# Half of the attention masks on GpSimd, and all projection weights loaded at the start of the second FFN pass

**Profile.** How to read it: one execution, slowest core, us unless ns; L and a number is a source line. 1 busy time by engine, 2 the same in 40 slices (tenths; PEclk the granted TensorE clock), 3 DMA queues, 4 the chain that set the end, 5 groups by cost and what they waited for, 6 DMA issues and landing times.

```text
span 7039.3 us, 40669 instructions; the slowest of 8 cores (6937.3 to 7039.3 us)
## 1 busy us (share of the span) xinstructions
PE 3941.4 (56%) x12250; PEld 1287.0 (18%) x12250; DVE 1864.2 (26%) x2793; ACT 1748.0 (25%) x2061; POOL 426.4 (6%) x831
## 2 busy tenths in 40 slices
PE   0236366384145575765445454464451777774988
PEld 0111111121011121211111111111110222221333
DVE  4423221312533222113434434334342000000111
ACT  0123133152133242433223132232231111110000
POOL 1000000000000000000000000000000000010000
PEclk9655555655556656555655655655555878897899
DMA  3210201101200000000110101101104111213555
GB/s 81 55 53 11 74 21 32 56 5 58 87 15 15 22 3 22 3 22 10 52 45 18 56 17 47 57 12 50 52 11 99 45 39 43 58 48 81 131 139 132
DMA packets 398230, 330.12 MB, mean 47 GB/s; under 512 B 322592, under 2 KB 326192, under 8 KB 398016
## 3 DMA queue, kind: packets, MB, share of 16 engines
q1 hardware_dynamic: 318752, 109.10, 7.0%
q0 software_dynamic: 41824, 138.58, 5.9%
q10 hardware_dynamic: 37440, 79.84, 3.8%
HBM read 197.29 MB, written 92.54 MB: 41 GB/s over the span
## 4 chain that ended last, share of the span: by engine, by line
PE 39%; DMA 21%; DVE 19%; ACT 11%; issue 6%; POOL 2%; SPq 1%; DVEq 1%; ACTq 1%; POOLq 0%
PE ps L1015 11%; PE ps L986 9%; PE ps L1148 7%; PE ps L1219 5%; DMA arena<-W_fc 4%; DMA arena<-W_proj 4%; DMA arena<-recd 3%; PE ps L1072 2%; ACT arena L996 2%; DVE arena L1004 2%; ACT arena L1162 2%; ACT arena L1038 2%; DVE arena L1051 2%; ACT arena L1034 2%; DMA arena<-x 2%
## 5 line engine op out<-in xcount | busy, mean ns | idle before, releaser
L996 ACT ACTIVATE arena<-ps 128x1024 bf16<-128x1024 f32 x992 | 990.2, 1024 | 1106.6 <-PE ps L986 644.8
L1015 PE MATMUL ps<-arena 128*65 128x512 bf16 x1984 | 950.2, 631 | 290.4 <-DVE arena L1004 234.4
L986 PE MATMUL ps<-arena 64*128 64x512 bf16 x1984 | 938.0, 621 | 247.0 <-ACT arena L996 238.2
L1072 PE MATMUL ps<-arena 128*128 128x512 bf16 x1024 | 342.5, 511 | 738.4 <-DVE arena L1082 537.5
L1004 DVE TENSOR_TENSOR arena<-arena 128x1024 bf16<-128x1024 bf16 x608 | 416.8, 692 | 1237.0 <-ACT arena L996 1236.1
L856 PE MATMUL ps<-arena 128*128 128x512 bf16 x1024 | 342.1, 508 | 392.6 <-ACT arena L863 211.4
L1219 PE MATMUL ps<-arena 128*128 128x512 bf16 x2048 | 497.9, 406 | 112.6 <-DMA arena<-h2d 112.6
L1148 PE MATMUL ps<-arena 128*128 128x512 bf16 x2048 | 542.0, 413 | 0.0
L1015 PEld LDWEIGHTS ps<-arena 128*65 128x65 bf16 x1984 | 268.7, 161 | 957.4 <-issue 957.4
L986 PEld LDWEIGHTS ps<-arena 64*128 64x128 bf16 x1984 | 193.9, 121 | 940.8 <-issue 940.8
L1051 DVE TENSOR_TENSOR arena<-ps,arena 64x1024 bf16<-64x1024 f32 x128 | 155.8, 1217 | 745.4 <-DMA arena<-recd 738.4
(11 more groups left out here) (147 smaller groups left out, 2797.1 us busy)
## 6 DMA issues: line engine op xcount, KB each, us to landing
h2d<-arena POOLq DMA_DIRECT2D x128, 256.0 KB, 2.5
arena<-h2d SPq DMA_DIRECT2D x32, 1024.0 KB, 7.4
arena<-recd POOLq DMA_DIRECT2D x64, 256.0 KB, 3.6
arena<-W_fc POOLq DMA_DIRECT2D x32, 512.0 KB, 4.8
arena<-W_fc ACTq DMA_DIRECT2D x32, 512.0 KB
arena<-W_proj POOLq DMA_DIRECT2D x32, 512.0 KB, 4.4
arena<-W_proj ACTq DMA_DIRECT2D x32, 512.0 KB
arena<-x SPq DMA_DIRECT2D x32, 512.0 KB, 4.3
```

The source lines that it names most:

```text
L986: E("pe", lambda t, kc=kc, hh=hh, qmc=qmc: t.matmul(bank(hh), k1f[kb:kb + 64, mck, 128 * kc:128 * (kc + 1)], q1f[kb:kb + 64, qmc, :], star ...
L996: E("act", lambda s_, pr=pr, buf=buf: s_.activation(buf[pr][:].rearrange("p a b -> p (a b)"), ps[0:128, 1024 * pr:1024 * (pr + 1)], AF.Exp ...
L1015: t.matmul(ps[0:65, 2048 + 512 * hh:2048 + 512 * (hh + 1)], vb[:, 1040 * g + 65 * kc: 1040 * g + 65 * (kc + 1)], buf[hh // 2][:, hh % 2, : ...
L1072: E("pe", lambda t, mc=mc, half=half, tci=tci: t.matmul(bank(2 + half), attn_m[:, mc, 128 * tci:128 * (tci + 1)], wo_w[mc][:, 512 * half:5 ...
```

**Starting point.**

| | before |
|---|---|
| time, median of 2 | 7040.08 us |
| time of the profiled execution | 7040.92 us |
| its span, slowest core | 7039.3 us |
| spans of the 8 cores | 6937.3 to 7039.3 us |
| TensorE matmul busy | 3941.4 us (56%) |
| VectorE busy | 1864.2 us (26%) |
| ScalarE busy | 1748.0 us (25%) |
| GpSimd busy | 426.4 us (6%) |
| TensorE idle until the mask (L1004) was done | 234.4 us, 94 times |
| TensorE idle until `h2d` was loaded (L1219) | 112.6 us, 20 times |
| granted TensorE clock, 300 to 5450 us (mostly attention) | 0.56 to 0.58 |
| the same, 5450 to 6440 us and 6440 to 7039 us (mostly the passes) | 0.84 and 0.88 |

**Reference program.**

```python
xn = _layernorm(x, axis=-1)
# _L0_attn_ref(xn, ...)
x = hidden
x = x + global_latent_attn(rmsnorm(x, norm1_w), ...)  # causal = i >= j
x = x + local_gqa_attn(rmsnorm(x, norm2_w), ...)      # 0 <= i - j < 256
# both: 16 heads of 64, 4 key/value heads
scores = einsum('bhqd,bhkd->bhqk', q, k) / sqrt(64)
probs = softmax(where(mask, scores, -1e30)); out = probs @ v
# _L0_ffn_ref(xn, ...)
h = qat_lora_linear(xn, W_fc, b_fc, A_fc, B_fc)       # 1024 -> 4096
h = gelu(h)
h = qat_lora_linear(h, W_proj, b_proj, A_proj, B_proj) # 4096 -> 1024
# result
x = x + s * silu(h)
```

**Change tried.** The mask product of the second pair of heads of each key block goes to GpSimd; that of the first stays on VectorE. The first 9 of the 32 tiles of the transposed projection weights, which had places of their own and were loaded in the sixth of the 8 steps of the first pass, get places over `wfcT` like the others, and all 32 are loaded at the start of the second pass.

```diff
-    _wpj_off = [39936 + o for o in (12352, 13376, 14400, 15424, 16448)] +                [72768, 73792, 74816, 75840]
-    wpjT = [V(f"wpjT_{k}", _wpj_off[k], 1024, BF16, [128, 1024])
-            for k in range(9)] +            [V(f"wpjT_{k}", 1024 * k, 1024, BF16, [128, 1024])
-            for k in range(9, 32)]
+    wpjT = [V(f"wpjT_{k}", 1024 * k, 1024, BF16, [128, 1024]) for k in range(32)]
...
                         if mask is not None:
-                            E("dve", lambda v, pr=pr, mask=mask, buf=buf:
+                            E("dve" if pr == 0 else "pool",
+                              lambda v, pr=pr, mask=mask, buf=buf:
                               v.tensor_tensor(
                                   buf[pr][:], buf[pr][:],
                                   mask[:].unsqueeze(1).broadcast_to(
...
-                if gsp == 5:
-                    for fk_ in range(9):
-                        wpj_load(fk_)
...
-        def wpj_load(fk):
-            E("sd",
-              lambda e, fk=fk: e.dma_start(
-                  out=wpjT[fk][:], in_=wqpjd[:, 128 * fk:128 * (fk + 1)],
-                  transpose=True),
-              reads=[("wqpj", i) for i in range(32)] + [f"wpjT_{fk}"],
-              writes=[f"wpjT_{fk}"])
-
         def ffn_pass2():
             act_set_load(ACT_SILU_SET)
-            for fk in range(9, 32):
-                wpj_load(fk)
+            for fk in range(32):
+                E("sd",
+                  lambda e, fk=fk: e.dma_start(
+                      out=wpjT[fk][:], in_=wqpjd[:, 128 * fk:128 * (fk + 1)],
+                      transpose=True),
+                  reads=[("wqpj", i) for i in range(32)] + [f"wpjT_{fk}"],
+                  writes=[f"wpjT_{fk}"])
```

**Forecast.** TensorE was taken to set the pace of attention's loop, about 3.8 us a key block; group ends 83, odd blocks 55, starts 10 and loads 27 sum to 175 us slower, giving 7215 us, range 7120 to 7340.

**Outcome.** Run time went up by 3.0%.

The changed kernel takes 7219.94 us (median of 11 executions, 7193.75 to 7266.68), the kernel before 7011.48 us beside it (median of 10, 6980.98 to 7064.58). The ratio is 1.0301, with a 95% interval of 1.0266 to 1.0336: 211 us slower (0.0301 x 7011.48), 187 to 236. The profiled execution of the changed kernel took 7193.75 us; its slowest core spans 7192.1 us.

The account below looks back on a forecast made before the run.

Parts of the forecast that it names:

- the sum of 175 us: Whole kernel: 83 us at group ends, 55 in odd key blocks, 10 at group starts and 27 for the weight loads.
- The ends of the 64 groups: Attention, end of each group: nothing hides the GpSimd mask, 2.0 us against 0.69, so 64 x 1.3 = 83 us.
- The loop hides a mask in even blocks: Attention's steady loop: TensorE's matmuls take about 3.8 us a key block, and a mask hides behind them.
- The odd blocks: Attention, odd key blocks: second exponential waits 0.94 us, moved mask ends 0.6 us late, about 90 blocks, 55 us.
- The starts of groups: Attention, where groups of heads start: the moved masks add perhaps 10 us.
- freeing VectorE gives nothing: Attention: taking half of the 608 masks off VectorE gains no time, since it idles for the exponentials anyway.
- The cost of one mask: Attention: a 1024-element mask product on GpSimd takes about 2.0 us, estimated from shorter operations; VectorE takes 0.69 us.
- The loads: Between the two FFN passes: 9 more transposing weight loads at 3.0 us each, with TensorE idle, 27 us.

**Why the prediction was right, and where its sum was short.**

The forecast was 7215 us, 7120 to 7340, slower by over 2%: a mask on GpSimd was taken to cost about 2.0 us, hidden in the loop of attention but not where a group of heads ends, and the moved weight loads to lengthen the gap between the FFN passes. The kernel took 7219.94 us, 3.0% more than before (1.0301, 1.0266 to 1.0336). Against the 7040 us known at the time 7215 is 2.5%; the kernel before measured 7011.48 us beside it, so the sum of 175 us was short of the 211 us measured (187 to 236). That the two times lie 5 us apart is luck: a sum 36 us short was added to a time 29 us too long.

**The main cause.** GpSimd multiplies a 128x1024 mask in 2.11 us, VectorE in 0.69 us, and where nothing hides the difference TensorE stands idle for it. Its idle time before the value matmuls rose from 290.4 to 458.5 us, by 168.1 us. With the masks alone moved it rose by 169.0 us, and the kernel was 184 us slower (135 to 234); with the loads alone moved it was 43 us slower (8 to 78).

**The ends of the 64 groups, forecast as 64 x 1.3 = 83 us: right.** They were 64 x 1.46 = 93 us, since the idle time went from 1.33 to 2.79 us. The 10 us between are a rounding in the forecast: its own terms, 0.19 us fixed and 1.9 ns an element, give 2.1 us for a mask of 1024, not 2.0. A kernel with GpSimd's masks in the last block of each group only was 93 us slower (47 to 139).

**The loop hides a mask in even blocks: right.** With 152 masks on GpSimd, all in even key blocks, the idle time before the value matmuls was 287.7 us, no more than before. What counts for this idle time is where the slow operation lies, not how many there are.

**The odd blocks, forecast as about 90 x 0.6 = 55 us: right in mechanism, sized too small.** The count was 88 and the sum 75.7 us: 78 waits of about 0.95 us and ten of 0.3. The reason given held: the second exponential of an odd block waits 0.94 us for the first mask. That is no dependency of the data; it comes from a name that overlaps both buffers. With all links of this kind removed and the masks still on GpSimd, the 88 waits were gone, the idle time before the value matmuls was 101 us shorter, and the kernel was 1.3% slower than before, not 3.0%. Part of this gain has nothing to do with the masks: 64 us less idle time before the matmuls that project the queries, where the kernel before has the same false wait.

**The starts of groups, forecast as 10 us more: nothing.** At 30 starts the wait for VectorE's mask went from 148.9 to 135.3 us: one mask fewer stands in VectorE's queue behind the product with the inverted sums. The forecast had said that freeing VectorE gives nothing, which was off by these 14 us. At ten other starts, those of the first group of a span, a wait for GpSimd's mask is new, 12.8 us in all. Together that is 1 us less, and 93 + 76 - 1 makes the 168 us.

**The cost of one mask, estimated as 2.0 us from the shorter operations: right,** 2.11 us. The Trainium skill, "GPSIMD Engine Reference", section "Elementwise — side-by-side cycle accounting", gives about 2.6 cycles an element at 1.2 GHz for two inputs, measured there with 32-bit numbers; worked out for 1024 elements this is 2.2 us, an estimate, and the trace of the 16-bit masks lies 0.1 us below it.

**The loads, forecast as 9 x 3.0 = 27 us: right for the gap, and incomplete.** 32 loads took 99.87 us where 23 took 71.09, so 28.8 us more; the gap's median over the cores went from 74.3 to 105.0 us. What the forecast left out was the place that the loads came from. This program waits for DMAs in waves: one ends after every 12 DMAs of a queue, and a wait is rounded up to the next end. In the sixth step of the first pass, where the loads had been, they completed a wave, and TensorE's wait for the seventh step's inputs was rounded up to its end. Without them that wait goes up to the end of the eighth step's loads, 20 us. Ending the wave there by hand, with the loads still moved, brought the first pass from 865 back to 843 us and the waits from five to four. This term of 20 us was missing altogether.

The measured terms are then 168 us before the value matmuls, 31 in the gap and 20 in the first pass, 219 us in all, within the interval of 187 to 236. Against the forecast's 175 that is 10 more at the group ends, 21 in the odd blocks, 11 less at the starts, 4 more in the gap, and the 20 that it did not have. In the profiled executions the 20 us do not show as a difference of stage lengths, since most cores of the kernel before had a lower clock in that pass; they show in the waits, and between cores at the same clock.

**What stays open.** Attention that was not changed ended between 5452 and 5477 us in different kernels (medians of the cores), so effects in it below some 25 us are read from waits and not from this. Whether the masks in even blocks cost anything at all (0.9979 to 1.0068) is not settled: they left TensorE's waits for masks as they were, but attention ended at 5493 us with them. How the moved masks would compare on a kernel that never had the false links was not run either.

**What to carry to other kernels.**

Before an operation goes to a slower engine, find the places where its result is the last thing awaited: the drain of a pipelined loop, and iterations that already start late. 64 of 304 masks made half of the masks' cost, and 152 others added no idle time before the value matmuls. Where a wait between two buffers has no reason in the data, look at what else overlaps them before another engine is tried. When a DMA is taken out of a queue whose waits are rounded to batches, look also at the waits that stay behind.

**What the runs showed of the hardware that was not expected.**

VectorE's masks became slower while GpSimd worked: 784 ns in the mean, 692 before. In the timeline a mask on VectorE that started at 5113.32 us, while GpSimd's ran from 5111.66 for 2.11 us, took 1.00 us; the 216 that met no GpSimd operation took 0.69, and with GpSimd's masks in last blocks only, the mean stayed at 692 ns. Of the 88 that started while GpSimd was in a mask, 87 took 0.55 us more than the time for which GpSimd was still busy, within 0.01 us: so these masks advanced by some 0.14 us of their 0.69 while GpSimd was busy (0.69 - 0.55), and no more. The Trainium skill, "SBUF — State Buffer", section "Who interferes with whom", has it that a VectorE instruction with two inputs in SBUF contends with a GpSimd instruction that reads SBUF, and that the one issued second is blocked; by that rule a mask on VectorE that starts second should wait for GpSimd's, and the trace agrees (1.00 us against 0.69 alone).

No idle time of TensorE in the changed kernel was traced to this, and VectorE had 1367.7 us of idle time before these masks. It can cost, though. With the links between the mask buffers removed, GpSimd began its first masks of a group before VectorE did. At 30 group starts VectorE's mask then took 2.27 to 2.28 us, and TensorE's waits for it were 179.9 us instead of 135.3:

```profile
4952.27 4.19 POOL L1006 TENSOR_TENSOR arena<-arena 128x1024 bf16<-128x1024 bf16 x2 [3.01 <-DMA arena<-recd]
4954.72 2.88 DVE L1006 TENSOR_TENSOR arena<-arena 128x1024 bf16<-128x1024 bf16 x2
4957.26 1.89 PE L1017 MATMUL ps<-arena 128*65 128x512 bf16 x4 [5.87 <-DVE arena L1006]
```
